# A macaron block on eight cores: the first operations of four engines in another order

## The chip, the cores and the metric

One Trainium2 chip, all eight cores, one batch row of 1024 tokens on each. The cores run the same program on their own row and don't talk to each other. The metric is device time in microseconds of the slowest core; lower is better.

## The reference, cut to what matters

Each core has x, 1024 tokens of width 128, and applies a half-weighted feed-forward block, a long-convolution mixer and the same feed-forward block again:

```
x = x + 0.5 * ffn(layernorm(x))
x = x + mixer(layernorm(x))
x = x + 0.5 * ffn(layernorm(x))

ffn(x):    gelu(x @ ternary(W1).T + b1) @ ternary(W2).T + b2
           ternary(w): scale = mean(abs(w)); clip(round(w / scale), -1, 1)
mixer(u):  z = rmsnorm(u) @ in_proj.T; three-tap causal convolution of every channel
           x2, x1, v = split(z)
           h[d, t] = sum over s of residues[d, s] * exp(log_poles[d, s] * t)
           y = (longconv(x1 * v, h) + x1 * v * D_skip) * x2
           y = y @ out_proj.T + u
           return y + (gelu(rmsnorm(y) @ l1.T) * (rmsnorm(y) @ l2.T)) @ l3.T
```

The change touches the first feed-forward block, the making of the two ternary weights and the making of the impulse response h (its first 32 values, as `impulse`, and the matrices `v_mat` and `q_mat` that carry the rest of the convolution as a state).

## The kernel before, in words

The 1024 tokens are 8 tiles of 128, taken two at a time as 4 blocks of 256 tokens (`NB` = 4). Every engine has its own program, written out by hand in one order, and waits on semaphores; nothing is planned at run time, so the order of the lines is the order of each engine's queue.

A block of the first feed-forward part goes through these steps. VectorE takes mean and variance of its two tiles (`stats`, L815: two batch statistics, two aggregates, one small operation `var`). GpSimd raises the variance to the power -1/2 (`ffn1_root`, L1245, through `inverse_root`, L1197). VectorE subtracts and scales (`ffn_norm`, L845, `xn`). TensorE turns the two tiles (`ffn_transpose`, L337). ScalarE copies the result in fp16 (`ffn_split_hi`, L636), VectorE takes what the copy left out (`ffn_split_lo`, L855), and TensorE multiplies both parts by the ternary first weights, one 128-wide quarter at a time (`ffn_up`, L343, quarter f of 4). ScalarE applies gelu to each quarter (`ffn_gelu`, L640), and VectorE splits quarter 1 (`hidden_lo`, L860). `ffn_down` (L358) multiplies by the second weights: in blocks 0 to 2 three quarters as fp32 products, quarter 1 as two fp16 products. VectorE adds the result to x (`ffn_residual`, L870) and at once goes on to the mixer's normalisation of that block (`mix_stats`, `mix_norm`, `mix_split_lo`), with GpSimd's `mix_root` between.

The ternary weights need a sum over the whole weight: ScalarE sums absolute values (`weight_sum`, L631), TensorE adds over partitions (the `ps_abs` products, L461 and L467), VectorE makes two thresholds and two comparisons (`weights_below`, `ternary`, L881 to L897). GpSimd widens three quarters of the second weight to fp32 (`w2_wide`, L1267).

The impulse response: TensorE spreads the poles (L459), ScalarE takes two exponentials (`v_all` L688, `q_all` L693), VectorE multiplies by the residues (`state_inputs`, L899), sums (`sum_states`, L906), turns (`impulse_rows`), adds the skip (`impulse_skip`) and splits in two fp16 halves (`impulse_halves`, L921). SP's queue then places `v_mat` (four transfers), stores the impulse and reads it back as `t_mat` (four), and places `q_mat` (eight), in that order, each behind its own wait. TensorE needs them only in the mixer's convolution, after L497.

GpSimd prepares the mixer's weights between the roots: `wprime`, the products with the short taps (`taps_in`, L1249, two taps and then one), their fp16 halves `wk_hi` (L1271) and `wk_lo` (`taps_lo`, two operations of 384 columns, L1258).

Load order on SP's queue: block 0 of x, small inputs, W1, block 1 of x, W2, residues, blocks 2 and 3 of x, biases, mixer weights, MLP weights. The change leaves it as it is. `keep_warm` (L449) issues fp16 products whose result nobody reads.

Of the kernel before, what the change touches and what calls it, by code (L numbers as in the profile page):

```python
# [8 lines left out]
ACT = mybir.ActivationFunctionType  # L9
# [10 lines left out]
K = 3  # L20
# [37 lines left out]
def macaron_core(nc, x, w1t, w2t, smalls, pole_rows, residue_rows, mix_w, mlp_w, out):  # L58
    with ExitStack() as ctx:
# [270 lines left out]
        def _(pe):  # L330
# [128 lines left out]
            pe.matmul(ps_poles, quad_of[:], lp_quads[:], start=True, stop=True).then_inc(poles_spread, 1)  # L459
            pe.wait_ge(abs_summed, 1)  # L460
            pe.matmul(ps_abs[0], ones_f[:], absum[:, 0:1], start=True, stop=True).then_inc(abs_total, 1)  # L461
            keep_warm(ps_x2, 2)
            pe.wait_ge(ident_ready, 1)
            ffn_transpose(0)
            keep_warm(ps_x2, 5)
            pe.wait_ge(abs_summed, 2)
            pe.matmul(ps_abs[1], ones_f[:], absum[:, 1:2], start=True, stop=True).then_inc(abs_total, 1)  # L467
            pe.wait_ge(w1_ready, 1)
            for f in range(NF):
                ffn_up(0, f)  # L470
            ffn_transpose(1)
# [146 lines left out]
        def _(act):  # L618
# [59 lines left out]
            def split_xvT(i):  # L678
# [7 lines left out]
            weight_sum(0)  # L686
            act.wait_ge(poles_spread, 1)
            act.activation(v_all[:, :, :].rearrange("p n s -> p (n s)"), ps_poles, ACT.Exp,  # L688
                           scale=sm[:, TO_END:TO_END + 1]).then_inc(v_exp, 1)
            ffn_split_hi(0)  # L690
            weight_sum(1)
            act.wait_ge(q_args, 1)
            act.activation(q_all[:, :, :].rearrange("p m t -> p (m t)"), q_all[:, :, :].rearrange("p m t -> p (m t)"),  # L693
                           ACT.Exp).then_inc(q_exp, 1)
            act.activation(warm[:, 1:2], ones_f[:, 0:1], ACT.Gelu)
# [107 lines left out]
        def _(dve):  # L803
# [146 lines left out]
            def transpose_xv(p):  # L950
# [13 lines left out]
            dve.wait_ge(ident_ready, 1)  # L964
            dve.tensor_copy(quad_of[:, :].rearrange("q (a c) -> q a c", a=QUADS),
                            ident[0:QUADS, 0:QUADS].unsqueeze(2).to_broadcast([QUADS, QUADS, C])).then_inc(quad_ready, 1)
# [3 lines left out]
            ffn_norm(0)  # L970
            weights_below(w1s[:], 0)
            ternary(w1s[:], 0, w1[:], w1_ready)
            dve.wait_ge(x_loaded[1], 16)
            stats(FFN1, span(1), False, ffn1_stat, lambda: ffn_split_lo(0))
            state_inputs()
            weights_below(w2s[:], 1)
            ffn_norm(1)
            ternary(w2s[:], 1, w2[:, :, :].rearrange("p f d -> p (f d)"), w2_ready)
            dve.wait_ge(x_loaded[2], 16)
            stats(FFN1, span(2), False, ffn1_stat, sum_states)  # L980
            ffn_split_lo(1)
            impulse_rows()

            def while_copied():
                impulse_skip()
                ffn_norm(2)

            hidden_lo(0, 1, while_copied)
            stats(FFN1, span(3), False, ffn1_stat)
            impulse_halves(lambda: ffn_split_lo(2))  # L990
            hidden_lo(1, 1)
            ffn_norm(3)
# [385 lines left out]
```

## Time and profile before

| | us |
|---|---|
| median of 3 runs | 85.61 (85.15 to 86.0) |
| the profiled execution, its own time | 85.76 |
| its span, slowest core (core 7) | 83.9 |
| spans of the eight cores | 81.6 to 83.9 |
| busy: TensorE 71.2, VectorE 66.6, ScalarE 51.2, GpSimd 40.5 | |

The span runs from the first to the last instruction of a core; the 1.9 us between span and time lie around it. In the rows, PE is TensorE, DVE VectorE, ACT ScalarE, POOL GpSimd, SP the queue of the loads. A timeline row gives start, duration, engine, line, operation, output<-input, size and count; where an instruction was idle before, the end in brackets says how long and what released it.

### The profile page before, as it was taken

Reading aid. Unit: us, or ns where it says so; the run is one execution under the profiler, and the core shown is the slowest. Engines: PE = TensorE matmul, PEld = TensorE weight load, DVE = VectorE, ACT = ScalarE, POOL = GpSimd, SP = SyncE. Lnnn points to the kernel's source line nnn. Section 1 sums busy time; section 2 is a strip of 40 time slices with the busy share of each in tenths; the row PEclk is TensorE's granted clock in tenths of the full one; section 3 lists DMA queues with packets and bytes.
Section 4 is the critical chain, followed back from the end, with each engine's and each line's share of the span. In section 5 each row is a group of like instructions: output and inputs, shape, how many; then the busy total and the mean of one; then the engine's idle time right before and its main releaser. Section 6 shows DMA issues by size and latency. Waiting matters only on the chain.

```text
span 83.9 us, 2103 instructions; the slowest of 8 cores (81.6 to 83.9 us)
## 1 busy us (share of the span) xinstructions
PE 71.2 (85%) x760; PEld 60.2 (72%) x760; DVE 66.6 (79%) x213; ACT 51.2 (61%) x133; POOL 40.5 (48%) x62
## 2 busy tenths in 40 slices
PE   3860995599999999998899985959989999999960
PEld 2400862279999999786899963839979999688840
DVE  5854699999779998866998078898799978997770
ACT  3813593868389999668959101645541689858700
POOL 6653049876084649989400003392512304977800
DMA  1249974600000000556220000000000000002203
GB/s 26 71 107 373 354 272 60 77 4 12 4 8 0 0 0 4 89 90 110 43 50 8 0 8 0 4 0 0 0 12 0 0 0 0 0 0 66 66 11 114
DMA packets 12678, 4.29 MB, mean 51 GB/s; under 512 B 10998, under 2 KB 11896, under 8 KB 12668
## 3 DMA queue, kind: packets, MB, share of 16 engines
q1 hardware_dynamic: 12660, 4.15, 19.6%
q8 instruction: 6, 0.10, 0.5%
q10 hardware_dynamic: 8, 0.01, 0.2%
q14 instruction: 4, 0.03, 0.1%
HBM read 3.07 MB, written 0.56 MB: 43 GB/s over the span
## 4 chain that ended last, share of the span: by engine, by line
PE 53%; DVE 19%; issue 10%; POOL 8%; DMA 4%; ACT 4%; POOLq 0%; DVEq 0%; ACTq 0%
PE bank L383 9%; DMA xres<-x 4%; PE bank L503 4%; PE bank L575 4%; PE bank L334 3%; POOL rstd L1198 3%; PE banks L355 3%; PE banks L514 3%; PE bank L413 3%; PE bank L412 3%; PE bank L416 3%; DVE bn L818 3%; PE banks L527 3%; PE banks L356 3%; POOL r_z L1198 3%
## 5 line engine op out<-in xcount | busy, mean ns | idle before, releaser
L1198 POOL TENSOR_TENSOR rstd<-var,mhalf 128x2 f32<-128x2 f32 x12 | 9.2, 763 | 21.6 <-DVE var L832 16.4
L383 PE MATMUL bank<-w_wide,h 128*128 128x128 f32 x64 | 11.6, 309 | 0.0
L1198 POOL TENSOR_TENSOR r_z<-z_ss,mhalf 128x2 f32<-128x2 f32 x4 | 2.9, 714 | 14.8 <-DVE sq L1090 10.2
L650 ACT ACTIVATE h<-banks,small_in 128x256 f32<-128x256 f32 x20 | 8.3, 480 | 2.5 <-PE banks L356 2.5
L383 PEld LDWEIGHTS bank<-w_wide,h 128*128 128x128 f32 x64 | 9.5, 214 | 0.1
L778 ACT ACTIVATE g<-bank 112x256 f32<-112x256 f32 x12 | 4.6, 383 | 6.2 <-PE bank L563 5.5
L841 DVE TENSOR_SCALAR xn<-xres,mv,rstd 128x128 f32<-128x128 f32 x16 | 7.2, 492 | 1.2 <-POOL rstd L1198 0.8
L355 PE MATMUL banks<-xnT_hi,w 128*128 128x256 f16 x24 | 7.0, 319 | 1.1 <-DVE xnT_lo L857 1.0
L452 PE MATMUL bank<-ones_h 128*128 128x256 f16 x29 | 6.3, 362 | 1.3 <-DVE ones_h L958 1.3
L356 PE MATMUL banks<-xnT_lo,w 128*128 128x256 f16 x24 | 7.1, 321 | 0.0
L561 PE MATMUL bank<-zT_hi,l_hi 128*112 128x256 f16 x24 | 6.6, 274 | 0.0
L562 PE MATMUL bank<-zT_lo,l_hi 128*112 128x256 f16 x24 | 6.5, 272 | 0.0
L563 PE MATMUL bank<-zT_hi,l_lo 128*112 128x256 f16 x24 | 6.5, 272 | 0.0
L575 PE MATMUL bank<-mlpw,gg 112*128 112x128 f32 x48 | 6.1, 277 | 0.3 <-DVE gg L1113 0.3
L372 PE MATMUL bank<-w,h_hi 128*128 128x128 f16 x32 | 5.9, 224 | 0.5 <-DVE h_lo L867 0.4
L818 DVE BATCH_NORM_STATS2 bn<-xres 128x6 f32<-128x128 f32 x24 | 5.8, 281 | 0.4 <-DMA xres<-x 0.2
L575 PEld LDWEIGHTS bank<-mlpw,gg 112*128 112x128 f32 x48 | 5.7, 192 | 0.6 <-DVE gg L1113 0.6
L373 PE MATMUL bank<-w,h_lo 128*128 128x128 f16 x32 | 5.9, 222 | 0.0
L867 DVE TENSOR_TENSOR h_lo<-h,h_hi 128x256 f16<-128x256 f32 x9 | 5.1, 572 | 0.4 <-ACT h_hi L653 0.3
L412 PE MATMUL bank<-xinT_hi,wk_hi 128*128 128x256 f16 (+1 forms) x24 | 5.4, 266 | 0.0
L413 PE MATMUL bank<-xinT_hi,wk_lo 128*128 128x256 f16 (+1 forms) x24 | 5.4, 265 | 0.0
L1113 DVE TENSOR_TENSOR gg<-bank,g 112x256 f32<-112x256 f32 x12 | 4.9, 417 | 0.6 <-ACT g L778 0.4
(171 smaller groups left out, 225.7 us busy)
## 6 DMA issues: line engine op xcount, KB each, us to landing
mlpw<-mlp_w SPq DMA_DIRECT2D x1, 592.0 KB, 8.1
mixw<-mix_w SPq DMA_DIRECT2D x1, 576.0 KB, 7.0
t_mat<-impulse_dram SPq DMA_DIRECT2D x4, 128.0 KB, 4.3
out<-xres SPq DMA_DIRECT2D x3, 128.0 KB, 2.1
xres<-x SPq DMA_DIRECT2D x2, 128.0 KB, 4.3
w_raw<-w1t SPq DMA_DIRECT2D x1, 256.0 KB, 5.9
w_raw<-w2t SPq DMA_DIRECT2D x1, 256.0 KB, 6.1
res_rows<-residue_rows SPq DMA_DIRECT2D x1, 256.0 KB, 6.2
```

The source lines that it names most:

```text
L355: pe.matmul(o, w1[:, cut], xnT_hi[:, n % 2, :], start=True, stop=False)
L356: pe.matmul(o, w1[:, cut], xnT_lo[:, n % 2, :], start=False, stop=True).then_inc(up_done, 1)
L383: pe.matmul(o, h32[:, n % 2, f, cut], w2_wide[:, f - 1 if f else 0, :], start=False, stop=False)
L412: pe.matmul(o, wk_hi[:, k, wc], xinT_hi[:, at.start + k:at.stop + k], start=k == 0, stop=False)
L413: pe.matmul(o, wk_lo[:, k, wc], xinT_hi[:, at.start + k:at.stop + k], start=False, stop=False)
L561: pe.matmul(o, l12_hi[:, m, :], zT_hi[:, i % 2, :], start=True, stop=False)
L562: pe.matmul(o, l12_hi[:, m, :], zT_lo[:, i % 2, :], start=False, stop=False)
L575: last = pe.matmul(o, gg[:, i, f, cut], l3[:, f, :], start=f == 0, stop=f == NG - 1)
L650: act.activation(h32[:, n % 2, f, :], ps, ACT.Gelu, bias=bias).then_inc(gelu_done, 1)
L818: last = dve.bn_stats(bn[:, which, t, :], xres[:, t, :])
L841: last = dve.tensor_scalar(dst[:, t, :], xres[:, tile, :], mv[:, which, tile, 0:1], rstd[:, which, tile:tile + 1], ALU.subtract, ALU.mult)
L1198: return pool.tensor_tensor(dst[:, at], src[:, at], mhalf[:, at], ALU.pow)
```

## The change

It reorders instructions; one operation changes its engine. On VectorE the quadrant table `quad_of` leaves for GpSimd; statistics of block 1 come ahead of the thresholds of W1, normalisation of block 1 and statistics of block 2 ahead of those of W2; all operations of the impulse response move from the first feed-forward blocks to the time of the mixer's first statistics. On TensorE the turn of block 0 comes ahead of the sum of W1, and the second sum and the turn of block 1 between the two halves of `ffn_up(0)`. On ScalarE both exponentials come ahead of the sum of W1, and the load of the gelu table ahead of the sum of W2. On GpSimd `decay_args` comes ahead of the first root, and roots, biases, `w2_wide` and taps change places.

```diff
--- before.py
+++ after.py
@@ -457,18 +457,20 @@
             pe.wait_ge(quad_ready, 1)
             pe.wait_ge(poles_loaded, 16)
             pe.matmul(ps_poles, quad_of[:], lp_quads[:], start=True, stop=True).then_inc(poles_spread, 1)
+            pe.wait_ge(ident_ready, 1)
+            ffn_transpose(0)
+            keep_warm(ps_x2, 4)
             pe.wait_ge(abs_summed, 1)
             pe.matmul(ps_abs[0], ones_f[:], absum[:, 0:1], start=True, stop=True).then_inc(abs_total, 1)
-            keep_warm(ps_x2, 2)
-            pe.wait_ge(ident_ready, 1)
-            ffn_transpose(0)
-            keep_warm(ps_x2, 5)
+            keep_warm(ps_x2, 6)
+            pe.wait_ge(w1_ready, 1)
+            for f in range(NF // 2):
+                ffn_up(0, f)
             pe.wait_ge(abs_summed, 2)
             pe.matmul(ps_abs[1], ones_f[:], absum[:, 1:2], start=True, stop=True).then_inc(abs_total, 1)
-            pe.wait_ge(w1_ready, 1)
-            for f in range(NF):
+            ffn_transpose(1)
+            for f in range(NF // 2, NF):
                 ffn_up(0, f)
-            ffn_transpose(1)
             keep_warm(ps_x2, 3)
 
             for f in range(NF):
@@ -683,16 +685,16 @@
             clear_taps(0, 2)
             act.wait_ge(small_loaded, 16)
             act.activation(decay[:], lp_state, ACT.Exp, scale=float(C)).then_inc(decay_exp, 1)
-            weight_sum(0)
+            act.wait_ge(q_args, 1)
+            act.activation(q_all[:, :, :].rearrange("p m t -> p (m t)"), q_all[:, :, :].rearrange("p m t -> p (m t)"),
+                           ACT.Exp).then_inc(q_exp, 1)
             act.wait_ge(poles_spread, 1)
             act.activation(v_all[:, :, :].rearrange("p n s -> p (n s)"), ps_poles, ACT.Exp,
                            scale=sm[:, TO_END:TO_END + 1]).then_inc(v_exp, 1)
+            weight_sum(0)
             ffn_split_hi(0)
+            act.activation(warm[:, 1:2], ones_f[:, 0:1], ACT.Gelu)
             weight_sum(1)
-            act.wait_ge(q_args, 1)
-            act.activation(q_all[:, :, :].rearrange("p m t -> p (m t)"), q_all[:, :, :].rearrange("p m t -> p (m t)"),
-                           ACT.Exp).then_inc(q_exp, 1)
-            act.activation(warm[:, 1:2], ones_f[:, 0:1], ACT.Gelu)
             ffn_gelu(0, 0)
             ffn_split_hi(1)
             for f in range(1, NF):
@@ -961,43 +963,38 @@
             dve.memset(x2_raw[:, 0:K - 1], 0.0)
             dve.memset(decay_c[:, :, 0:1], 0.0)
             dve.memset(impulse[:, C:HW], 0.0)
-            dve.wait_ge(ident_ready, 1)
-            dve.tensor_copy(quad_of[:, :].rearrange("q (a c) -> q a c", a=QUADS),
-                            ident[0:QUADS, 0:QUADS].unsqueeze(2).to_broadcast([QUADS, QUADS, C])).then_inc(quad_ready, 1)
             dve.memset(v_mat[:], 0.0).then_inc(v_zeroed, 1)
             dve.wait_ge(x_loaded[0], 16)
             stats(FFN1, span(0), False, ffn1_stat)
             ffn_norm(0)
+            dve.wait_ge(x_loaded[1], 16)
+            stats(FFN1, span(1), False, ffn1_stat)
+            ffn_split_lo(0)
             weights_below(w1s[:], 0)
             ternary(w1s[:], 0, w1[:], w1_ready)
-            dve.wait_ge(x_loaded[1], 16)
-            stats(FFN1, span(1), False, ffn1_stat, lambda: ffn_split_lo(0))
-            state_inputs()
+            ffn_norm(1)
+            dve.wait_ge(x_loaded[2], 16)
+            stats(FFN1, span(2), False, ffn1_stat)
             weights_below(w2s[:], 1)
-            ffn_norm(1)
+            ffn_split_lo(1)
             ternary(w2s[:], 1, w2[:, :, :].rearrange("p f d -> p (f d)"), w2_ready)
-            dve.wait_ge(x_loaded[2], 16)
-            stats(FFN1, span(2), False, ffn1_stat, sum_states)
-            ffn_split_lo(1)
-            impulse_rows()
-
-            def while_copied():
-                impulse_skip()
-                ffn_norm(2)
-
-            hidden_lo(0, 1, while_copied)
-            stats(FFN1, span(3), False, ffn1_stat)
-            impulse_halves(lambda: ffn_split_lo(2))
+            ffn_norm(2)
+            hidden_lo(0, 1)
+            stats(FFN1, span(3), False, ffn1_stat, lambda: ffn_split_lo(2))
             hidden_lo(1, 1)
             ffn_norm(3)
             ffn_residual(0)
-            mix_stats(0)
+            state_inputs()
             ffn_split_lo(3)
+            mix_stats(0, sum_states)
             hidden_lo(2, 1)
             ffn_residual(1)
             mix_norm(0)
+            impulse_rows()
             mix_stats(1, lambda: hidden_lo(3, 1))
+            impulse_skip()
             mix_split_lo(0)
+            impulse_halves(lambda: None)
             ffn_residual(2)
             mix_stats(2)
             mix_norm(1)
@@ -1232,6 +1229,9 @@
             pool.wait_ge(cleared, 1)
             pool.affine_select(ident[:], ident[:], pattern=[[-1, P]], compare_op=ALU.not_equal, fill=1.0,
                                base=0, channel_multiplier=1).then_inc(ident_ready, 1)
+            pool.wait_ge(ident_ready, 1)
+            pool.tensor_copy(quad_of[:, :].rearrange("q (a c) -> q a c", a=QUADS),
+                             ident[0:QUADS, 0:QUADS].unsqueeze(2).to_broadcast([QUADS, QUADS, C])).then_inc(quad_ready, 1)
             pool.memset(brow[:], 0.0).then_inc(brow_zeroed, 1)
             pool.memset(q_mat[:], 0.0).then_inc(q_zeroed, 1)
 
@@ -1250,10 +1250,10 @@
                 cols = wprime[:, D:3 * D].unsqueeze(1).to_broadcast([P, k.stop - k.start, 2 * D])
                 return pool.tensor_tensor(wk[:, k, :], cols, srows[:, k, :], ALU.mult)
 
+            decay_args()
             ffn1_root(0)
-            decay_args()
             ffn1_root(1)
-            bias_parts()
+            ffn1_root(2)
 
             def taps_lo(part):
                 at = slice(part * D, (part + 1) * D)
@@ -1261,13 +1261,13 @@
 
             pool.wait_ge(mix_loaded, 16)
             link(pool.tensor_scalar(wprime[:], wins, prew, 1.0, ALU.mult, ALU.mult))
-            taps_in(slice(0, K - 1))
-            ffn1_root(2)
+            bias_parts()
             pool.wait_ge(w2_ready, 1)
             pool.tensor_scalar(w2_wide[:, 1:, :], w2[:, NH:NF, :], 1.0, 1.0, ALU.mult, ALU.mult)
             pool.tensor_scalar(w2_wide[:, 0, :], w2[:, 0, :], 1.0, 1.0, ALU.mult, ALU.mult).then_inc(w2_wide_ready, 1)
+            taps_in(slice(0, K - 1))
+            ffn1_root(3)
             link(taps_in(slice(K - 1, K)))
-            ffn1_root(3)
             link(pool.tensor_scalar(wk_hi[:], wk[:], 1.0, 1.0, ALU.mult, ALU.mult))
             mix_root(0)
             taps_lo(1)
```

## Rows read from the trace of the kernel before

**Rows 1.** All cores: span and mean granted TensorE clock of three of them.

```profile
core 0: 82.7 us, clock 1.000
...
core 3: 81.6 us, clock 1.000
...
core 7: 83.9 us, clock 1.000
```

**Rows 2.** Core 7 in stretches: busy us of PE, PEld, DVE, ACT, POOL; PEclk, DMA.

```profile
20.00:24.00 4.00, 4.00 (x36) 3.84 (x34) 3.23 (x11) 2.37 (x7) 1.73 (x3) 1.00 0.04 8
24.00:28.00 4.00, 4.00 (x41) 3.83 (x40) 3.68 (x14) 3.55 (x9) 2.43 (x4) 1.00 0.02 4
```

**Rows 3.** Chain of core 7: the load of block 0 of x.

```profile
0.73 3.39 DMA xres<-x
```

**Rows 4.** DMA issues of core 7: blocks 0 and 1 of x, median to landing.

```profile
xres<-x SPq DMA_DIRECT2D x2, 128.0 KB, 4.3
```

**Rows 5.** Timeline of core 7: loads, ternary weights, first products.

```profile
2.64 0.44 SPq L293 DMA_DIRECT2D xres<-x  x1
...
7.57 0.63 ACT L634 ACTIVATE below<-w_raw 128x512 f32<-128x512 f32 x1 [3.05 <-DMA w_raw<-w1t]
...
9.75 0.75 DVE L896 SCALAR_TENSOR_TENSOR w<-w_raw,thresh,below 128x512 f16<-128x512 f32 x1
...
10.42 0.48 DVE L818 BATCH_NORM_STATS2 bn<-xres 128x6 f32<-128x128 f32 x2
...
11.38 1.28 ACT L695 ACT_TABLE_LOAD   x1
...
16.55 0.39 PE L355 MATMUL banks<-xnT_hi,w 128*128 128x256 f16 x1 [0.99 <-DVE xnT_lo L857]
...
21.60 0.27 PE L355 MATMUL banks<-xnT_hi,w 128*128 128x256 f16 x1
```

**Rows 6.** Timeline of core 7, VectorE: operations of the impulse response.

```profile
11.50 0.69 DVE L904 TENSOR_TENSOR v_all<-v_all,res_rows 128x512 f32<-128x512 f32 x1
...
15.15 0.66 DVE L909 TENSOR_REDUCE h_cols<-v_all 128x32 f32<-128x512 f32 x1
...
19.36 0.18 DVE L923 CAST impulse<-h_rows 128x32 f16<-128x32 f32 x1
...
19.78 0.19 DVE L926 TENSOR_TENSOR impulse<-h_rows,impulse 128x32 f16<-128x32 f32 x1
```

**Rows 7.** Timeline of core 7: VectorE beside GpSimd, blocks 0, 1 and 3.

```profile
17.56 0.72 POOL L1251 TENSOR_TENSOR wk<-wprime,mixw 128x256 f32<-128x256 f32 x1
...
17.59 0.97 DVE L867 TENSOR_TENSOR h_lo<-h,h_hi 128x256 f16<-128x256 f32 x1
...
20.34 1.11 DVE L841 TENSOR_SCALAR xn<-xres,mv,rstd 128x128 f32<-128x128 f32 x2
...
23.06 0.17 DVE L828 TENSOR_SCALAR var<-mv 128x2 f32<-128x2 f32 x1
...
23.38 0.71 POOL L1198 TENSOR_TENSOR rstd<-var,mhalf 128x2 f32<-128x2 f32 x1 [2.27 <-DVE var L828]
...
24.06 2.06 POOL L1260 TENSOR_TENSOR wk_lo<-wk,wk_hi 128x384 f16<-128x384 f32 x2
...
25.01 1.20 DVE L841 TENSOR_SCALAR xin<-xres,mv,rstd 128x128 f32<-128x128 f32 x2
...
29.33 0.60 DVE L841 TENSOR_SCALAR xin<-xres,mv,rstd 128x128 f32<-128x128 f32 x2
```

**Rows 8.** Timeline of TensorE, core 3: the mixer's turn of block 1.

```profile
27.89 0.38 PE L334 MATMUL bank<-ident,xin 128*128 128x128 f32 x2
```

**Rows 9.** The same of core 0.

```profile
28.14 0.38 PE L334 MATMUL bank<-ident,xin 128*128 128x128 f32 x2
```

**Rows 10.** The same of core 7.

```profile
30.20 0.38 PE L334 MATMUL bank<-ident,xin 128*128 128x128 f32 x2
```

**Rows 11.** Waits of TensorE on core 1, 43 to 49.5 us: in total, times, longest.

```profile
PE banks L527 <- issue: 0.9, 1, 0.9
```

## The prediction, written before the change was run

> **What bounds the kernel now.** I read the spans of the cores first, then core 7's stretches, its timeline up to 30 us, and the same turn of block 1 on other cores. The spans run from 81.6 to 83.9 us, and the metric is the last core [rows 1]. On core 7 TensorE is busy without a gap from 20 to 28 us, and VectorE beside it 3.23 and 3.68 of 4 us [rows 2]: TensorE is the bound there, VectorE close behind. Before that nobody is: core 7 gets W1 at 7.5 us, its first up product of block 1 starts at 16.55 after a wait of 0.99 us for VectorE [rows 5], and the product takes 0.39 us there against 0.27 us at 21.60, so TensorE runs its first blocks at the lower of its two levels (1.2 and 2.4 GHz).
>
> The point that I follow is the mixer's turn of block 1, the last place where VectorE still works in the changed order. It starts at 27.89 us on core 3, 28.14 on core 0, 30.20 on core 7 [rows 8 to 10]. From there the order is the old one, and the rest of the span is 53.7 us on cores 3 and 7 (81.6 - 27.89, 83.9 - 30.20) and 54.6 on core 0 [rows 1, 8 to 10]. Part of that difference is a stall of TensorE inside the state products, 0.9 us on core 1 [rows 11], which core 7 does not have. So core 7 is last because its head is late by 2 us, and others follow it closely because they stall later.
>
> **The change part by part, on core 7.**
>
> Up to the first weight. Block 1 of x lands at 7.9 us: issued at 2.64, and 4.3 us is the mean of the two loads of which the first took 3.39 [rows 3 to 5], so 2.64 + 5.2. Now VectorE does its statistics first (0.48 for the two batch statistics, about 0.4 for the rest) and the split of block 0 (0.4), to 9.1 us; the sum of W1, ready at 8.3 [rows 5], waits for that. Thresholds and comparison take about 0.7, the ternary 0.75 [rows 5]: W1 is ready at 10.65 instead of 10.5. The turn of block 0 and both exponentials lie before 8.3 us, in time in which TensorE and ScalarE wait for W1; they cost nothing unless W1 came over 1 us earlier. The gelu table's 1.28 us [rows 5] moves from 11.4 to about 8.6, into the wait for W2, and the first gelu is free at 11.8.
>
> `quad_of` on GpSimd has no row. Two sides: 0.2 us (less than any GpSimd row here), or 1.9, if VectorE's long memset holds it. I take 0.3; the poles are needed only for an exponential that waits before 7.5 us, so even 1.9 moves nothing behind it on the queues (the memset `q_mat`, `decay_args`, the first root) past 8.3.
>
> To the normalised block 3. Half of `ffn_up(0)` from 10.7 to 11.8, second sum to 12.1, turn of block 1 to 12.6 (all at the lower level), ScalarE's copy to 13.1, VectorE's split to 13.5: `ffn_up(1)` can start at 14.0 behind the other half, 2.5 us earlier than [rows 5] show. VectorE goes on with the ternary of W2 (0.75, to 14.2), block 2's normalisation (0.6 as in [rows 7], to 14.8), `hidden_lo` of block 0 (to 15.45), the batch statistics of block 3; then it waits for ScalarE, which has four gelus, a scaling and a double gelu ahead of the copy of block 2 and ends it at about 16.5. Split to 16.95, the rest of the statistics to 17.35, root 0.71 to 18.1, then the normalisation behind the 0.72 us product of the taps that follows the root on GpSimd: 19.2. Before it ended at 21.45 [rows 7]. Gain so far 2.2 us.
>
> What is paid back. Between here and the mixer's first variance stand now the residual (0.35), `state_inputs` (0.69 [rows 6], and 0.2 of waiting for GpSimd's `wk_hi`), the split of block 3 (0.35), batch statistics (0.4), `sum_states` (0.6 of its 0.66), aggregates and variance (0.45): 19.15 + 3.05 = 22.2 at its end, against 23.23 [rows 7]. Gain 1.0. Then the root (0.71) and, as before, a normalisation that is held by both operations of `wk_lo` (2.06 [rows 7]): it ends at 25.05, before 26.21. From there to the end of block 1's normalisation were 3.7 us (26.21 to 29.93 [rows 7]); now the turn, the skip and the two halves stand in between, 0.55 together [rows 6]: 29.3 instead of 29.93. TensorE, which has been waiting (about 1.1 us ahead of block 3's turn, 1.1 us ahead of the mixer's first), turns block 1 at 29.35 instead of 30.20. **Core 7 gains 0.85 us.** These waits are what is late next: VectorE is the bound, and the earlier products of TensorE are not worth their 2.5 us.
>
> On SP's queue the four `v_mat` transfers start at about 20 instead of 12.3 and the impulse is stored at 27.4 instead of 20. Both are early enough: `t_mat` waits for ScalarE's clearing anyway, at 33.2 before and some 0.8 earlier now, and `q_mat` stands behind it.
>
> **The other cores.** Block 1 of x lands within some tenths of the same time, and with the new order VectorE starts there and not with W1. All cores should therefore turn block 1 at 29.0 to 29.4 us: core 7 gains, cores 0 and 3, at 28.14 and 27.89 [rows 8, 9], lose about 1 us. The slowest core is then one with a stall of half of [rows 11]: 29.35 + 53.7 + 0.5 = 83.55, 0.35 below 83.9. The profiled execution took 85.76, 0.15 over the median of 85.61; with the 1.9 us around the span I expect 85.4 there, and against the median **85.25 us**. One per cent (0.86 us) is about what a measurement of this kernel can tell from no change: I forecast none that can be told, 84.8 to 86.2.
>
> Two rules beside this. The rows show a normalisation of 0.60 us taking 1.20 beside `wk_lo`, and a split of 0.97 us that ended 0.28 after the taps' product [rows 7]. The Trainium skill ("SBUF — State Buffer", "SBUF: two separate sides") says that VectorE and GpSimd share one pair of ports under an exclusive lock, and the loser waits for the whole instruction; the rows agree, and the third rival is what that does where the sum lets VectorE win. The other: the sum of W2 takes absolute values behind the gelu table now, and here it ran under the exponential's table without a load. The Trainium skill ("ScalarE: Activation LUTs", "Table sets: the hidden batching unit") puts abs in every set, by which nothing is added; were it not so, two loads of its 2.7 us would give an estimate of 5 us on ScalarE, or 2.6 by the 1.28 of the row, which shows no pause behind the load.
>
> **The rivals.**
>
> TensorE stays the bound. Its products run nearly without a gap from 7 us on now, so the upper level may come at 10.5 to 12 us instead of 21. Then turn, copies and gelus of blocks 1 and 2 come 0.85 us earlier, VectorE waits less, and block 1 is turned at 28.4 on all cores: 28.4 + 53.7 + 0.5 = 82.6, that is 84.3 us in the median. For it speaks that the products are there; against it that VectorE, at 3.68 of 4 us already [rows 2], gets 2 us more to do in just that stretch.
>
> VectorE is held by GpSimd (slower). `hidden_lo` of block 0 meets the product of two taps, block 3's normalisation the first taps' third product and then `wk_hi`, `state_inputs` too. If VectorE loses each time, the first costs 0.45 behind the wait for ScalarE, the second 0.75 (up to 1.11 was seen [rows 7]), and the mixer's `hidden_lo` of block 3 some 0.5 behind `wk_lo`: 1.7 in all, 29.35 + 1.7 = 31.05, a median of 86.9. It decides from the point where the sum of such losses passes 0.35. Worse, the same gaps of TensorE may cost it the upper level. For it: 1.1 to 1.2 us of such a loss already stand in [rows 7]. Against it: in the old order most of these meetings cost only one operation.
>
> More tables. If abs needs another table, 2.6 us on ScalarE ahead of the first gelu, of which 1.3 lie in the wait for W2: 86.6.
>
> **How the numbers follow.** My forecast 0.43, the first rival 0.30, the second 0.24, tables 0.03. Faster by over 1% (below 84.75): most of the first rival and a little of the forecast, 0.32. Slower by over 1% (above 86.5): most of the second and of the third, 0.24. The rest, 0.44, lies within. The range takes in the first rival with 0.3 below it and the second whole: 84.0 to 86.9.
>
> **What would show it.** Right: W1 ready near 10.6 on every core; `ffn_up(1)` from about 14; block 3 normalised near 19.2; TensorE idle for about 1 us ahead of block 3's turn and of the mixer's first; block 1's turn near 29.3 on all cores, and the spans closer together. Wrong: that turn at 28.4 or earlier with TensorE gapless (first rival); VectorE operations of over 1 us beside GpSimd's `wk` products (second); table loads beyond one ahead of the first gelu (third). It is wrong altogether if the slowest core is not decided in this head, but by the stalls behind 43 us.

## The result, and the profile after

| | before | after |
|---|---|---|
| median | 85.38 us (4 runs) | 86.41 us (4 runs, 85.97 to 86.83) |
| ratio | | 1.016, 95% interval 1.011 to 1.021 |
| spans of the profiled execution | 81.6 to 83.9 | 83.0 to 84.5 |
| W1 ready, mean of the cores | 9.43 (8.4 to 10.5) | 9.99 (9.7 to 10.5) |
| block 1's mixer turn, mean | 28.74 (27.9 to 30.2) | 29.62 (29.3 to 30.1) |
| from the one to the other | 19.31 | 19.63 |

The change costs 1.6%. "W1 ready" is here the end of the `ternary` of W1; the last three rows are read from the timelines of all eight cores. The change made the cores alike, at the level of the late ones: core 7 gained 0.18 us at the turn, core 0 lost 1.29 and core 3 2.02. The forecast of this turn, 29.35 on every core, was 0.27 low in the mean and 0.7 low on the last ones.

The loss is no matter of one core: of 56 executions of the kernel before that ran beside the experiments, 36 were in the faster of the two states that a chip shows, and in these the span of a core was 82.7 us in the mean and that of the slowest 83.6; in the changed kernel's eight executions (these four and four of e0) they were 83.9 and 84.7. Core 7 was the slowest, alone or with another, in only 8 of the 36.

These are the spans and clocks of the profiled execution that answer [rows 1]:

```profile
core 0: 83.3 us, clock 1.000
...
core 3: 84.5 us, clock 0.954
...
core 7: 83.7 us, clock 0.997
```

Core 3 is the slowest now. Its stretches, with the columns of [rows 2]:

```profile
20.00:24.00 4.00, 3.52 (x31) 2.99 (x32) 3.68 (x14) 2.83 (x8) 1.06 (x3) 1.00 0.29 35
24.00:28.00 4.00, 3.07 (x31) 2.85 (x31) 3.90 (x16) 2.39 (x6) 2.34 (x4) 1.00 0.28 35
```

Core 7 before had TensorE busy for 4.00 of 4 us in both; now TensorE has gaps and VectorE is busy for 3.68 and 3.90 of 4. The bound changed its engine. TensorE on core 3, with the products and the turn of [rows 5, 8]:

```profile
13.38 0.42 PE L355 MATMUL banks<-xnT_hi,w 128*128 128x256 f16 x1
...
17.54 0.27 PE L355 MATMUL banks<-xnT_hi,w 128*128 128x256 f16 x1
...
20.18 0.44 PE L334 MATMUL bank<-ident,xn 128*128 128x128 f32 x2 [1.61 <-DVE xn L843]
...
29.91 0.44 PE L334 MATMUL bank<-ident,xin 128*128 128x128 f32 x2
```

`ffn_up(1)` starts 3.2 us earlier than on core 7 in [rows 5], the products take 0.27 us by 17.54, and then TensorE stands for 1.61 us until VectorE has normalised block 3. VectorE of that core, answering [rows 5 to 7], and GpSimd beside it:

```profile
7.51 0.49 DVE L820 BATCH_NORM_STATS2 bn<-xres 128x6 f32<-128x128 f32 x2 [1.04 <-DMA xres<-x]
...
9.50 0.75 DVE L898 SCALAR_TENSOR_TENSOR w<-w_raw,thresh,below 128x512 f16<-128x512 f32 x1
...
14.84 1.62 DVE L869 TENSOR_TENSOR h_lo<-h,h_hi 128x256 f16<-128x256 f32 x1
...
18.47 1.66 DVE L843 TENSOR_SCALAR xn<-xres,mv,rstd 128x128 f32<-128x128 f32 x2 [0.60 <-POOL rstd L1195]
...
20.38 0.68 DVE L906 TENSOR_TENSOR v_all<-v_all,res_rows 128x512 f32<-128x512 f32 x1
...
23.83 1.81 DVE L843 TENSOR_SCALAR xin<-xres,mv,rstd 128x128 f32<-128x128 f32 x2 [0.27 <-POOL rstd L1195]
```

```profile
14.93 1.26 POOL L1251 TENSOR_TENSOR wk<-wprime,mixw 128x512 f32<-128x512 f32 x1
...
18.41 0.72 POOL L1251 TENSOR_TENSOR wk<-wprime,mixw 128x256 f32<-128x256 f32 x1
...
19.22 0.83 POOL L1271 TENSOR_SCALAR wk_hi<-wk 128x768 f16<-128x768 f32 x1
...
23.78 1.78 POOL L1260 TENSOR_TENSOR wk_lo<-wk,wk_hi 128x384 f16<-128x384 f32 x2
```

Read the two together. `h_lo` needs 0.42 us alone (the second one of this core took that) and 1.62 here: it starts at 14.84, the product of the taps begins 0.09 us later and ends at 16.19, `h_lo` at 16.46. The normalisation of block 3 meets the third tap and then `wk_hi`: 1.66 us for 0.60. The mixer's first meets both halves of `wk_lo`: 1.81 for 0.60. Together 3.47 us, on VectorE's path, and 3.46 to 3.48 on every core. Core 7 before paid 0.55, 0.51 and 0.60 at the same three places [rows 7], 1.66 us, while TensorE was the bound.

The Trainium skill ("SBUF — State Buffer", "SBUF: two separate sides") has it that GpSimd's instructions and those of VectorE that have two SBUF inputs or run in a 2-port mode hold one shared pair of ports by an exclusive lock, for a whole instruction. The trace agrees: each of the three ends 0.08 to 0.27 us after GpSimd's instruction. By the starts of these rows `h_lo` came 0.09 us first and was held all the same, so the starts do not tell which of the two will wait.

The end of the span has a second part. Core 3 again, in stretches (columns as above):

```profile
46.00:48.00 2.00, 2.00 (x91) 2.00 (x91) 0.00 (x0) 0.10 (x1) 0.00 (x0) 1.00 0.00 0
48.00:50.00 2.00, 1.76 (x22) 1.35 (x19) 1.54 (x6) 0.00 (x0) 0.00 (x0) 0.85 0.03 8
50.00:52.00 2.00, 1.50 (x8) 0.97 (x5) 1.58 (x7) 0.40 (x2) 0.75 (x1) 0.50 0.00 0
...
54.00:56.00 2.00, 2.00 (x12) 2.00 (x11) 2.00 (x5) 0.87 (x5) 1.78 (x3) 0.50 0.00 0
56.00:58.00 2.00, 2.00 (x18) 1.92 (x17) 1.49 (x6) 1.02 (x4) 1.36 (x2) 0.94 0.00 0
```

TensorE fell to the lower of its two levels (1.2 and 2.4 GHz) at about 49.4 us, where the convolution ends and the output projection begins, having been busy for 2.00 and 1.76 us of the two stretches, and was granted the upper one again at about 56.2. From the turn to the end core 3 needs 54.6 us, the seven cores without that fall 53.6 to 54.1. Cores 4 and 7 turned block 1 later than core 3 (30.05 and 30.02 us) and ended 0.8 us sooner: in this execution the last core was decided by the fall.

The fall is not the change's doing. In the kernel before core 1, which [rows 1] leave out, had it at the same place:

```profile
core 1: 83.4 us, clock 0.938
```

```profile
50.00:52.00 2.00, 1.72 (x7) 1.56 (x8) 1.74 (x6) 0.24 (x2) 0.75 (x1) 0.50 0.01 4
```

It needed 55.3 us from the turn to the end, but turned block 1 at 28.14 and so was not the last. In the mean of the eight cores of the two profiled executions the way from the turn to the end was 54.2 us before and is 53.9 now: what was lost lies ahead of the turn. The slowest core of each of the four runs above has a mean clock of 0.973 or less, but in two of e0's four it has 0.989 and 1.000, so a fall is not needed to be last.

### The profile page after: what moved, and what is told of

It reads as the page before. It is cut to its first block, busy times and chain, and to the rows that moved or that the text cites. A ratio compares the mean times of both kernels' runs of the same rounds, so it can differ in the third digit from the quotient of the medians.

```text
span 84.5 us, 2109 instructions; the slowest of 8 cores (83.0 to 84.5 us)
## 1 busy us (share of the span) xinstructions
PE 72.9 (86%) x763; PEld 61.6 (73%) x763; DVE 67.9 (80%) x212; ACT 51.5 (61%) x133; POOL 40.5 (48%) x63
## 4 chain that ended last, share of the span: by engine, by line
PE 41%; DVE 36%; DMA 6%; issue 5%; POOL 4%; ACT 3%; SPq 2%; DVEq 0%; ACTq 0%; POOLq 0%
DMA xres<-x 6%; DVE h_lo L869 5%; DVE bn L820 4%; DVE xn L843 4%; PE bank L505 4%; PE bank L541 4%; PE bank L577 4%; PE bank L334 3%; PE banks L516 3%; POOL rstd L1195 3%; DVE xin L843 3%; PE banks L529 3%; PE bank L413 3%; PE bank L416 3%; PE bank L412 3%
## 5 line engine op out<-in xcount | busy, mean ns | idle before, releaser
L1195 POOL TENSOR_TENSOR rstd<-var,mhalf 128x2 f32<-128x2 f32 x12 | 9.1, 755 | 21.2 <-DVE var L834 14.8
L383 PE MATMUL bank<-w_wide,h 128*128 128x128 f32 x64 | 10.6, 287 | 0.0
L1195 POOL TENSOR_TENSOR r_z<-z_ss,mhalf 128x2 f32<-128x2 f32 x4 | 2.9, 714 | 15.2 <-DVE sq L1087 10.5
L383 PEld LDWEIGHTS bank<-w_wide,h 128*128 128x128 f32 x64 | 8.4, 191 | 0.0
L452 PE MATMUL bank<-ones_h 128*128 128x256 f16 x32 | 7.3, 381 | 1.3 <-DVE ones_h L960 1.3
L563 PE MATMUL bank<-zT_hi,l_hi 128*112 128x256 f16 x24 | 7.2, 299 | 0.0
L565 PE MATMUL bank<-zT_hi,l_lo 128*112 128x256 f16 x24 | 7.1, 297 | 0.0
L564 PE MATMUL bank<-zT_lo,l_hi 128*112 128x256 f16 x24 | 7.1, 297 | 0.0
L334 PE MATMUL bank<-ident,xn 128*128 128x128 f32 x16 | 3.8, 327 | 3.4 <-DVE xn L843 3.4
L334 PEld LDWEIGHTS bank<-ident,xn 128*128 128x128 f32 x16 | 2.2, 177 | 5.8 <-issue 2.9
L869 DVE TENSOR_TENSOR h_lo<-h,h_hi 128x256 f16<-128x256 f32 x9 | 5.8, 647 | 0.2
L452 PEld LDWEIGHTS bank<-ones_h 128*128 128x128 f16 x32 | 4.1, 137 | 2.5 <-DVE ones_h L960 1.3
```

The costliest lines, as they stand in the source:

```text
L334: last = pe.transpose(ps[:, t * P:(t + 1) * P], src[:, t, :], ident[:])
L383: pe.matmul(o, h32[:, n % 2, f, cut], w2_wide[:, f - 1 if f else 0, :], start=False, stop=False)
L452: pe.matmul(ps, ones_h[:, 0:P], ones_h[:], start=True, stop=True)
L563: pe.matmul(o, l12_hi[:, m, :], zT_hi[:, i % 2, :], start=True, stop=False)
L869: dve.tensor_tensor(h_lo[:, n % 2, f, :], h32[:, n % 2, f, :], h_hi[:, n % 2, f, :], ALU.subtract)\
L1195: return pool.tensor_tensor(dst[:, at], src[:, at], mhalf[:, at], ALU.pow)
```

## The experiments

Two theories of the loss stand first. Theory A: the impulse operations, moved behind block 3's normalisation, fill VectorE where it is the bound. Theory B: VectorE waits there for GpSimd's wide products for the mixer's weights. C, D and E come with the runs that test them. The expectations of e1 to e4 call something else C: that the last core is decided by a fall of TensorE's clock behind 45 us, whatever the head does. It expected 86 to 86.6 us of e1 and e3 both; they came to 88.20 and 84.42. The diffs are cut to the lines that matter. The table has every run; its ratios are to the kernel before on the same chip, the other columns are means over eight cores of the profiled execution (of e12 only the times are used); "between" is from W1 ready to the turn, 19.31 before and 19.63 with the change. e0, run as the measure beside e5 to e7, repeated the result.

> The changed kernel once more, as the measure for the three runs beside it. Both theories: 1.0 to 2.1% slower than before, block 1's mixer turn about 19.65 us behind the end of W1's comparison on every core.

| | median us | ratio (95% interval) | W1 ready | turn | between |
|---|---|---|---|---|---|
| e1 | 88.20 | 1.032 (1.020 to 1.044) | 10.86 | 31.21 | 20.36 |
| e2 | 87.06 | 1.019 (1.009 to 1.030) | 10.69 | 29.90 | 19.22 |
| e3 | 84.42 | below before by 1.2 us | 10.82 | 27.20 | 16.39 |
| e4 | 86.99 | 1.017 (1.005 to 1.030) | 11.03 | 30.41 | 19.38 |
| e0, the change again | 86.40 | 1.015 (1.007 to 1.022) | 10.15 | 29.78 | 19.63 |
| e5 | 85.85 | 1.006 (0.998 to 1.013) | 9.58 | 29.12 | 19.54 |
| e6 | 87.52 | 1.024 (1.017 to 1.031) | 9.18 | 30.73 | 21.55 |
| e7 | 84.78 | 0.994 (0.988 to 0.999) | 10.07 | 27.88 | 17.81 |
| e8 | 84.78 | 0.991 (0.987 to 0.994) | 10.32 | 28.11 | 17.79 |
| e10 | 86.63 | 1.012 (1.002 to 1.022) | 10.21 | 29.10 | 18.89 |
| e11 | 85.93 | 1.006 (1.001 to 1.011) | 10.46 | 29.25 | 18.79 |
| e12 | 84.57 | 0.990 (0.985 to 0.995) | | | |
| e13 | 87.32 | 1.017 (1.002 to 1.032) | 10.64 | 30.12 | 19.48 |
| e14 | 84.89 | 0.994 (0.989 to 0.999) | 10.68 | 28.07 | 17.39 |

**e1 and e2: the change cut in two.** e1 takes the new orders of VectorE and GpSimd with the old ones of TensorE and ScalarE, e2 the reverse.

```diff
 e1: VectorE, GpSimd as after; TensorE, ScalarE as before
 e2: TensorE, ScalarE as after; VectorE, GpSimd as before
```

> Orders of VectorE and GpSimd new, those of TensorE and ScalarE old. Theory A (VectorE is the bound, because the impulse operations now stand in its loaded stretch) and theory B (GpSimd's wide products hold VectorE) both put the loss into these two orders: 86.3 to 87.2 us, the mixer's turn of block 1 at 29.8 us or later on all cores. Theory C (the slowest core is decided behind 45 us, by TensorE falling to its lower level there) expects what the whole change gave, 86.0 to 86.6, whatever the head does.

> Orders of TensorE and ScalarE new, those of VectorE and GpSimd old. Theories A and B: no loss, 84.9 to 85.6 us, the mixer's turn of block 1 between 27.5 and 29.5 us as before. Theory C: near 85.4. If the loss is in TensorE's order (the sum of W2 behind half of the first up products), 86 or more.

Neither half is harmless. e1 loses most: on core 3 the normalisation of block 2, beside four of GpSimd's operations, takes

```profile
14.19 2.37 DVE L841 TENSOR_SCALAR xn<-xres,mv,rstd 128x128 f32<-128x128 f32 x2
```

for two operations of 0.30 us. Against both theories e2 loses too, and not behind W1 (19.22 us) but ahead of it: VectorE on core 0 waits for the sum of W1, which now stands behind two exponentials on ScalarE and block 0's turn with its unread products on TensorE,

```profile
9.11 0.16 DVE L887 TENSOR_SCALAR thresh<-bank 128x1 f32<-128x1 f32 x1 [2.19 <-PE bank L464]
```

and the exponentials behind `decay_args`, which the old GpSimd order has after the first root (ScalarE waits 2.36 us for it on that core).

**e3: without the wide products.** Both halves, `wk_hi` and `wk_lo`, are set to zero early instead, so the mixer's v and x1 are not computed.

```diff
-            taps_in(slice(0, K - 1))
             ffn1_root(3)
-            link(taps_in(slice(K - 1, K)))
-            link(pool.tensor_scalar(wk_hi[:], wk[:], 1.0, 1.0, ALU.mult, ALU.mult))
             mix_root(0)
-            taps_lo(1)
-            taps_lo(0)
```

> The whole change, but GpSimd leaves out the products with the short taps and their fp16 halves (wk, wk_hi, wk_lo; the halves are set to zero once, early), so the mixer's v and x1 are zero. Theory B: 84.9 to 85.5 us, VectorE's two-input and copy operations at 0.35 to 0.45 us each, block 1's turn near 28.3. Theory A: the 1.5 us of impulse operations still stand ahead of the mixer's first variance, 86.0 to 86.4, turn near 29.4. Theory C: 86 to 86.5 with a core at a lower mean clock last.

The three operations on core 1:

```profile
15.16 0.43 DVE L869 TENSOR_TENSOR h_lo<-h,h_hi 128x256 f16<-128x256 f32 x1
...
18.14 0.60 DVE L843 TENSOR_SCALAR xn<-xres,mv,rstd 128x128 f32<-128x128 f32 x2 [0.60 <-POOL rstd L1195]
...
22.43 0.60 DVE L843 TENSOR_SCALAR xin<-xres,mv,rstd 128x128 f32<-128x128 f32 x2 [0.25 <-POOL rstd L1195]
```

All three are back at their own length, and W1 to turn takes 16.39 us instead of 19.63: 3.24 us, for 3.47 in the rows. That GpSimd also has less to do is not what gains it, as VectorE waits for the two roots as long as in the changed kernel (0.60 and 0.25 us, for 0.60 and 0.27). Theory B holds, for the new order.

**e4: the impulse early again.** `state_inputs`, `sum_states`, `impulse_rows`, `impulse_skip` and `impulse_halves` go back in among blocks 1 to 3.

```diff
             stats(FFN1, span(2), False, ffn1_stat)
+            state_inputs()
             weights_below(w2s[:], 1)
...
-            hidden_lo(0, 1)
+            hidden_lo(0, 1, sum_states)
...
             ffn_residual(0)
-            state_inputs()
...
```

> The whole change, but the impulse operations of VectorE stand early again: state_inputs behind the statistics of block 2, the sum inside the first hidden split (where VectorE stands still for GpSimd anyway), the rest around the next one. Theory A: block 1's turn at 28.5 to 28.9, 85.1 to 85.6 us. Theory B: no more than 0.3 us better than the change, 86.1 to 86.4, the waits for GpSimd as long as before. Theory C: 86.0 to 86.5.

W1 to turn is 19.38, 0.25 us less than with the change, though the three operations are held 0.8 us less here as well (`h_lo` 1.15 us, the normalisation 1.43). Theory A is worth 0.25 us at most, 0.3% of the time, and not the loss.

**e5: the same cut in the old order.** The products that e3 leaves out are taken out of the kernel before.

> The kernel before with GpSimd's wide products for the mixer's weights left out (the three tap products, wk_hi, wk_lo; zeros instead, so two of the mixer's three convolved inputs are bias only), the same cut as in e3. Theory B (VectorE waits for GpSimd's wide products, and in the new order for longer): in the old order the rows of before show 0.55 us lost by hidden_lo of block 0, 0.5 by the normalisation of block 3 and 0.6 by the mixer's first, so the turn of block 1 comes 1.0 to 1.65 us earlier than before, a smaller gain than the 2.4 to 3.2 of e3, and the new order without the products (e3) is then the faster of the two by about a microsecond. Rival (the products cost both orders alike): turn at 26 to 27 us, and e5 at least 1 us faster than e3.

Here they cost nothing: W1 to turn is 19.54 us without them, 19.31 with them, the time 0.6% up with an interval that holds 1. That missed what both the theory and its rival expected. The reason is on core 1, TensorE and VectorE:

```profile
17.62 0.42 PE L356 MATMUL banks<-xnT_lo,w 128*128 128x256 f16 x1
...
21.28 0.27 PE L355 MATMUL banks<-xnT_hi,w 128*128 128x256 f16 x1
```

```profile
19.80 0.60 DVE L841 TENSOR_SCALAR xn<-xres,mv,rstd 128x128 f32<-128x128 f32 x2
21.48 0.42 DVE L873 SCALAR_TENSOR_TENSOR xres<-bank,xres 128x256 f32<-128x256 f32 x1 [1.08 <-PE bank L373]
```

The normalisation takes 0.60 us, but the residual then waits 1.08 us for TensorE. With the products, on core 7 before, the same residual waited 0.36:

```profile
21.80 0.42 DVE L873 SCALAR_TENSOR_TENSOR xres<-bank,xres 128x256 f32<-128x256 f32 x1 [0.36 <-PE bank L373]
```

TensorE's products of 256 columns shorten from 0.42 to 0.27 us in that stretch. 0.42 us is what they take on core 1 before at 16 us, where the granted clock is 0.50, the lower level; on core 1 of e5 the rows grant 1.00 all along, so only their length speaks for the lower level there. On cores 0 to 2 they shorten only at 21.2 to 21.4 us, which can have cost e5 some tenths. But on cores 3 to 7, where they are short from the start of block 2, W1 to turn is 19.28 us, and 19.27 on the same cores before. In the old order TensorE is the bound and the holding lies under it; in the new order TensorE is ahead and the same products decide. Freed of them the new order (e3) is the faster by 1.4 us, though on another chip.

**e6: W1's chain first again.** Theory C: the 0.56 us by which W1 is later are a loss that can be had back.

```diff
 TensorE
-            ffn_transpose(0)
-            keep_warm(ps_x2, 4)
             pe.wait_ge(abs_summed, 1)
             pe.matmul(ps_abs[0], ...)
+            keep_warm(ps_x2, 2)
...
+            ffn_transpose(0)
-            keep_warm(ps_x2, 6)
+            keep_warm(ps_x2, 8)
 ScalarE
+            weight_sum(0)
             act.wait_ge(q_args, 1)
...
-            weight_sum(0)
 VectorE
+            weights_below(w1s[:], 0)
+            ternary(w1s[:], 0, w1[:], w1_ready)
             dve.wait_ge(x_loaded[1], 16)
-            stats(FFN1, span(1), False, ffn1_stat)
-            ffn_split_lo(0)
-            weights_below(w1s[:], 0)
-            ternary(w1s[:], 0, w1[:], w1_ready)
+            stats(FFN1, span(1), False, ffn1_stat, lambda: ffn_split_lo(0))
```

> The whole change, but W1's chain first again: on TensorE the sum of W1 ahead of the turn of block 0, on ScalarE the sum of absolute values ahead of the two exponentials, on VectorE thresholds and comparisons of W1 ahead of block 1's statistics. Theory C (0.5 us of the loss is a later W1): W1 is ready at 8.4 to 10.5 us as before, block 1's mixer turn follows 19.6 us behind it, 0.4 to 0.6 us earlier than with the whole change on the same chip, and the time 0.3 to 0.6 us lower. Rival (VectorE's later work, bound to the landings of block 1 and W2, sets the turn): W1 earlier, turn where it was, no gain.

W1 is ready 0.97 us earlier than in e0 and the turn 0.95 us later. Core 3 shows why: statistics of block 1 now come behind the ternary, and the normalisation waits for their root,

```profile
12.05 0.60 DVE L843 TENSOR_SCALAR xn<-xres,mv,rstd 128x128 f32<-128x128 f32 x2 [0.81 <-POOL rstd L1194]
```

where in the changed kernel it follows the ternary at once. Of the 1.92 us by which W1 to turn is longer than in e0, that wait is 0.81, and the statistics and the split that now lie behind W1 fill the rest. Theory C falls: with everything else in the new order, block 1's statistics ahead of W1 are worth more than the earlier W1. As e6 moves W1's chain on three engines at once, what TensorE's part of it alone is worth is not shown.

**e7: the wide products moved, nothing left out.**

```diff
 GpSimd
+            pool.wait_ge(dve_split, 1)
             taps_in(slice(0, K - 1)).then_inc(taps_done, 1)
+            taps_in(slice(K - 1, K)).then_inc(taps_done, 1)
             ffn1_root(3)
-            link(taps_in(slice(K - 1, K)))
-            link(pool.tensor_scalar(wk_hi[:], wk[:], 1.0, 1.0, ALU.mult, ALU.mult))
-            mix_root(0)
...
+            pool.wait_ge(wk_copied, 1)
+            pool.wait_ge(ffn_normed, 4)
             taps_lo(1)
             taps_lo(0)
+            mix_root(0)
 ScalarE, behind the copy of q
+                    act.wait_ge(taps_done, 2)
+                    act.activation(wk_hi[:], wk[:], ACT.Copy).then_inc(wk_copied, 1)
```

> The whole change, with GpSimd's wide products placed where VectorE has least to lose: the three tap products wait until hidden_lo of block 0 is done, wk_hi is made by ScalarE behind the copy of q, wk_lo starts behind the normalisation of block 3 and ahead of the mixer's first root. Nothing is left out. Theory B: hidden_lo of block 0 falls from 1.6 to 0.42 us, the normalisation of block 3 from 1.66 to 0.6, the mixer's first from 1.8 to 0.6; some 0.9 us of it come back as state_inputs or a split waits for wk_lo; the turn of block 1 1.5 to 2.5 us earlier than with the whole change, the time 1 to 2 us lower, below before. Rival (VectorE is full anyway and the holding only moves): the losses turn up in other operations of VectorE, the turn moves by less than 0.7 us.

```profile
15.01 0.42 DVE L872 TENSOR_TENSOR h_lo<-h,h_hi 128x256 f16<-128x256 f32 x1
...
16.76 0.74 DVE L837 TENSOR_SCALAR var<-mv 128x2 f32<-128x2 f32 x1
...
18.43 0.60 DVE L846 TENSOR_SCALAR xn<-xres,mv,rstd 128x128 f32<-128x128 f32 x2 [0.60 <-POOL rstd L1198]
...
19.28 1.38 DVE L909 TENSOR_TENSOR v_all<-v_all,res_rows 128x512 f32<-128x512 f32 x1
...
23.31 0.60 DVE L846 TENSOR_SCALAR xin<-xres,mv,rstd 128x128 f32<-128x128 f32 x2 [0.26 <-POOL rstd L1198]
```

On core 3 all three operations are free. The holding now sits on `var` (0.74 for 0.17) and `state_inputs` (1.38 for 0.68), 1.27 us instead of 3.47. The turn comes 1.90 us earlier than in e0, the time is 1.6 us lower, and for the first time a kernel that leaves nothing out is below before (0.994).

**e10 and e11: two of e7's moves alone.**

```diff
 e10
-            mix_root(0)
+            pool.wait_ge(ffn_normed, 4)
             taps_lo(1)
             taps_lo(0)
+            mix_root(0)
 e11
+            pool.wait_ge(dve_split, 1)
             taps_in(slice(0, K - 1))
```

> The whole change, and of e7's three moves only the last: wk_lo starts behind the normalisation of block 3 and ahead of the mixer's first root. By theory B the mixer's first normalisation falls from 1.8 to 0.6 us; wk_lo, from 19.7 to about 22, holds state_inputs or what follows for 0.7 to 0.9 us and may hold back the root by some tenths: turn of block 1 0.3 to 0.9 us earlier than with the whole change. If the holding only moves: turn within 0.2 us of the change's.

> The whole change, and of e7's three moves only the first: the product of two taps waits until hidden_lo of block 0 is done. hidden_lo falls from 1.62 to 0.42 us and TensorE's wait ahead of block 0's last down products goes (0.6 us); but the root of block 3 now stands behind the taps on GpSimd, to about 16.2, and block 3's normalisation still meets the third tap and wk_hi. By theory B the turn comes 0.4 to 1.0 us earlier than with the whole change; with e10 these two make most of e7's 1.9 us. If the holding only moves: below 0.3 us.

W1 to turn falls by 0.74 us in e10 and by 0.84 in e11, together 1.58 of e7's 1.82. Each of the two takes away a holding of 1.2 us and gets two thirds of it: in e10 `state_inputs` on core 3 pays,

```profile
20.41 1.36 DVE L906 TENSOR_TENSOR v_all<-v_all,res_rows 128x512 f32<-128x512 f32 x1
...
24.43 0.60 DVE L843 TENSOR_SCALAR xin<-xres,mv,rstd 128x128 f32<-128x128 f32 x2 [0.27 <-POOL rstd L1195]
```

In the time of the slowest core the intervals of both overlap e0's.

**e8: more unread products.** On top of e7. Theory D: the falls to the lower level decide the last core.

```diff
-            keep_warm(ps_warm, 4)
+            keep_warm(ps_warm, 6)
             project_out(0)
             project_out(1)
-            keep_warm(ps_warm, 3)
+            keep_warm(ps_warm, 9)
```

> e7 with more products whose result nobody reads around the mixer's output projection (6 for 4 ahead of the first piece, 9 for 3 ahead of the third), where TensorE waits for VectorE. Theory D (the last core is last because its TensorE fell to the lower level in this stretch): fewer cores with a mean clock below 0.97 that fall between 49 and 57 us, the time 0.3 to 0.8 us below e7's 84.8. Rival: the falls seen in e7 began at 42 us, in the convolution's products, which this leaves as it was: no difference, 84.6 to 85.1.

84.78 us, as e7. In the profile of e8 one core still has a fall around 46 to 50 us (a granted clock of 0.78 and 0.79 in two stretches of 4 us), in that of e7 none had one in the projection, so this run could not show what it was made for. D is neither shown nor refuted.

**e12: `state_inputs` into the wait for the root.** On top of e7.

```diff
             hidden_lo(1, 1)
+            state_inputs()
             ffn_norm(3)
             ffn_residual(0)
-            state_inputs()
```

> e7, with state_inputs on VectorE ahead of the normalisation of block 3, where VectorE waited 0.6 us for the root, instead of behind the residual, where wk_lo held it for 1.38 us. Theory B: the normalisation at most 0.2 us later, the operations behind it 0.7 to 1.2 us earlier as far as VectorE goes; then the second of the split parts from ScalarE is late next, so the turn 0.3 to 0.8 us earlier than in e7, the time 0.2 to 0.6 us lower. Rival (ScalarE's gelus of block 2 set the mixer's first statistics): turn within 0.2 us of e7's.

84.57 us, 0.990 of before; 0.2 us below e8 beside it, which the intervals do not tell apart.

**e13 and e14: block 1 of x ahead of W1.** Theory E: W1 is late on the late cores since its thresholds wait behind block 1's landing. e13 is the change with that order of loads, e14 the sum of e7, e8, e12 and e13.

```diff
-            sp.dma_start(w1s[:], w1t)...
             sp.dma_start(xres[:, T4:half, :], x[:, T4:half, :])...
+            sp.dma_start(w1s[:], w1t)...
```

> The whole change, with block 1 of x loaded ahead of W1 on SP's queue instead of behind it. Theory E (in the changed order W1 is late on the late cores because its thresholds stand behind block 1's statistics, which wait for block 1's landing): the statistics of block 1 wait for the landing by at most 0.5 us on every core (1.4 to 1.8 on the late ones before), W1 is ready at 9.7 to 10.2 us on all cores instead of 9.7 to 11.1, the last core's turn of block 1 comes 0.4 to 0.8 us earlier, the time 0.3 to 0.7 us below the whole change's 86.4. Rival (W1 itself then lands later by what block 1 gains): W1 ready as late as before, no difference.

> e12 with the added unread products of e8 and the load order of e13. By theory E the time is 0.3 to 0.6 us below e12's 84.6; by its rival 84.4 to 84.8. Either way below before by 1 to 2%.

The rival was right. On core 5 of e13 the statistics of block 1 wait for nothing, but ScalarE waits for W1,

```profile
8.81 0.63 ACT L636 ACTIVATE below<-w_raw 128x512 f32<-128x512 f32 x1 [2.50 <-DMA w_raw<-w1t]
```

and W1 is ready at 9.7 to 11.7 us. ScalarE waits for W1 on all eight cores, 0.28 to 2.50 us: what block 1 gains on the queue W1 loses. e14 gains nothing measurable by it. The best versions are e7, e8, e12 and e14, about 1% below before (their intervals end at 0.994 to 0.999) and 2% below the change.

## Why the prediction was wrong

The forecast of no difference, 85.25 us, is 1.2 us too low. Two steps failed: the time until block 3 is normalised, and the choice of the core that decides. Step by step:

- **The start of `ffn_up(1)`, the tables, the waits of TensorE: right.** It starts at 12.2 to 13.5 us (forecast: 14.0). One table load answers that of [rows 5], and the sum of W2 runs behind it without another:

```profile
7.71 1.28 ACT L696 ACT_TABLE_LOAD   x1
...
9.12 0.61 ACT L636 ACTIVATE below<-w_raw 128x512 f32<-128x512 f32 x1
```

  The Trainium skill's rule on abs ("ScalarE: Activation LUTs", "Table sets: the hidden batching unit") and this trace agree. On core 3 TensorE waits 1.61 us ahead of block 3's turn and 0.93 ahead of the mixer's first, for 1.1 and 1.1 in the text.
- **The normalisation of block 3 ends at 19.2 us: this step failed.** From W1 ready to there the prediction had 8.55 us (10.65 to 19.2), the cores took 9.86 (9.99 to 19.85). It gave `hidden_lo` 0.65 us and the normalisation 1.1; the cast and `h_lo` took 0.48 and 1.62 on core 3, the normalisation 1.66. That is the rival of VectorE held by GpSimd (the second of the list, called the third in the part on rules), whose two prices at these places, 0.45 and 0.75, sum to 1.2. The meetings were seen, and given too little weight, because in the rows before most of them had cost one operation. e3 and e11 show that these waits were on the path. e5 shows why the rows before could give the length of a wait but not its price: under a TensorE that was the bound the same holding cost the turn nothing.
- **From there to the turn: 9.77 us for a forecast of 10.15.** The mixer's first normalisation, held by `wk_lo`, had its full price in the sum (about 2.1 us, measured 1.81).
- **W1: forecast 0.66 us too late.** W1 was ready at 9.99 in the mean and not at 10.65. On cores 1, 3, 4 and 7 VectorE starts from block 1's landing, as forecast, after waits of 0.92 to 1.49 us; it came at 7.2 to 7.8 us and not at 7.9. On cores 5 and 6 block 1 was there, and VectorE waits 0.23 us for the total of W1: the sum is ready on ScalarE at 6.63 us and stands behind block 0's turn and its unread products on TensorE until 7.70. The text says that the earlier turn and exponentials cost nothing "unless W1 came over 1 us earlier". On core 6 it did, and W1 was ready 0.98 us later than before (8.72, then 9.70). These 0.66 us and the 0.38 of the step above hide all but 0.27 of the 1.31 that the normalisation of block 3 was late.
- **All cores alike: right.** The turns lie within 0.8 us, before within 2.3. But six cores lost 0.3 to 2.0 us by it and two gained 0.1 and 0.2.
- **"Core 7 is last because its head is late": this step failed too.** It was so in the one execution that was read; in the 36 above the last core is now one and now another. What counts is then the mean of the cores, and by the forecast's own 29.35 that was to become 0.6 us later: the mean turn before was 28.74. It became 0.88 later. The sum took core 7's gain of 0.85 for the kernel's.
- **The rest of the span, 53.7 and a stall of 0.5.** The stall of [rows 11], 0.4 to 0.9 us on four cores before, is on none now, and seven cores needed 53.6 to 54.1. The term was put for the wrong delay: core 3 needed 54.6, for the fall of its clock, and with its turn at 29.91 that makes its 84.5 where the text has 83.55. That a fall moves the last core back is read from spans, and e8 could not test it. The prediction's own sign of being wrong altogether, a last core decided behind 43 us, was seen in this execution, but by the clock and not by the stalls.
- **The first rival** had one half right: TensorE's products of 256 columns shorten to 0.27 us at 10.5 to 15 us, and no longer at 19 to 21 as on most cores before. It gave next to nothing, as VectorE was the bound by then: core 4, with short products from 10.55 us on, took 19.56 us from W1 to the turn, core 3, with short ones from about 15, 19.66.

## What to carry to other kernels

When an edit takes the bound away from one engine, look through the old trace for delays of the next one that were hidden: here 1.66 us of waiting for GpSimd stood in the rows for nothing and became 3.47 us on the path. Sum such meetings at the full length of the other engine's instruction, and place that instruction where its neighbour waits or works from PSUM (e7). And work an edit's sum out for every core, the earliest as well as the last: an order that evens the cores out can do it at the level of the last, and the last core of one profile need not be the last in the next.

## What the runs showed of the hardware

- A small instruction is held as well: `var`, 128 x 2 numbers, took 0.74 us beside the taps' product in e7 and 0.17 at the same place in the changed kernel. Batch statistics (0.48) and the splits that read PSUM (0.42) in the same stretch kept their length.
- `quad_of`, 1.9 us on VectorE beside a long memset of GpSimd, takes 0.28 us on GpSimd.
- Cores that run the same program on the same schedule fell to the lower level in the output projection or did not: in the profiled executions core 1 of the kernel before, core 3 of the changed one and cores 4 and 6 of e0, each for about 7 us. Why one core and not its neighbour stays open.
